# Summing the scan states by accumulating DMAs, and rounding the attention weights on ScalarE, in a fused decoder layer

## The chip, the cores and the metric

The kernel runs on one core of one Trainium2 chip. The metric is the device time of one execution in microseconds (us). Before the change the median of three runs is 708.8 us (707.52 to 709.82). A core has a matrix engine (TensorE, PE), a vector engine (VectorE, DVE), an activation engine (ScalarE, ACT), a general engine (GpSimd, POOL) and a queue engine (SyncE, SP) that issues transfers. The engines run side by side and wait for one another by semaphores.

## The reference, cut to what matters

Four sequences of 256 tokens (1024 tokens), width 256. Three blocks, each followed by a layer norm: attention with 16 heads of 128, a state-space scan with 16 states that is gated by the attention result, and a mixture of experts with a shared expert.

```python
x = layernorm(x + attention(x, W_Q, W_K, W_V, W_O))       # 16 heads, causal
# scan block, on ctx, gated by x; u, dt, B, C come from ctx
def step(state, inp):
    d, b, c, u = inp
    dA = exp(d[..., None] * A)
    state = state * dA + (d * u)[..., None] * b[:, None, :]
    y = einsum('bdn,bn->bd', state, c)                    # sum over the 16 states n
    return state, y
y = y + D * u;  y = y * silu(x)
x = layernorm(x + y)
x = layernorm(x + experts(x) + shared_expert(x))
```

## The kernel before

One function, `decoder_layer`, writes an instruction stream for each engine by hand. fp32 matmuls are made of three rounded ones: every operand is split into a high part (`hi`, rounded to the matmul's input format) and a low part (`lo`, the rest), and `split_mm` adds hi·hi, lo·hi and hi·lo. The scan is independent of the attention up to the gate, so its 16 states are worked on beside the 16 heads.

The attention is a loop over 8 pairs of heads (`pair_pe`, `pair_act`, `pair_dve`, `pair_pool`, `pair_loads`; the first and the last pair stand outside the hardware loop, 6 are in it). A pair has two halves, i = 0 and 1, one head each. In a half PE does, in this order: the Q projection of the next head, the second half of the last head's output projection, four transposes of the attention weights of this head ("turn", L1079), the K projection of the next head, this head's context, the next head's scores, and the first half of this head's output projection. At the end of i = 1 come the values of the next two heads. All results but `acc` go through a ring of four PSUM banks. A bank is written again only when it has been read: ACT rounds it (`q_hi`, `pT_hi`, `k_hi`, `z_hi`, `v_hi`, all L515) and DVE then subtracts (`q_lo`, `pT_lo`, ... L743, L745) or, for scores, masks them (L783, L785). ACT computes the exponentials (L543, L545) and multiplies by the inverses that DVE makes (L792; L552, L554).

Each half also works on a state n of the scan, in two parts m = 0, 1 of 128 channels, 128x1024 elements each:
- ACT: `da` = exp(dt·A) (L559).
- POOL: `make_dbu` (L387), `dbu` = dtu times the broadcast row of B.
- DVE: `scan` (L798), then `times_c` (L804), which multiplies `state` in place by the broadcast row of C.
- POOL: `add_y` (L392), which adds `state` to `y`. The next scan of this part waits for it (`y_added`), since it overwrites `state`.

In DVE's order the scan (n, 1) stands between `k_lo` and `z_lo`, `times_c` (n, 1) after the masks, and the scan (n+1, 0) right after it: in i = 0 ahead of the next head's `q_lo`, in i = 1 ahead of the inverses of the last heads, on which the end of the pair depends.

POOL also splits the weights that the heads ahead need (`split`, L336 the high part, L338 the low part): in every half `wqk` (128x512) and `wo` (128x256), in i = 0 also `wv` (128x512). SP loads them into one raw buffer each. In SP's order (`pair_loads`) a half's loads of `wqk`, `wo` and `wv` stand behind the two broadcast loads of B and C of the half before, and these wait for `times_c` (n, 1) (`cmul`, L274). After the loop POOL computes the norm's small tiles (`norm_scale`), adds the last part of m = 0 to `y`, and DVE the last part of m = 1 (L914).

Of the kernel before, what the change touches and what calls it, by code (L numbers as in the profile page):

```python
# [63 lines left out]
def decoder_layer(nc, ins, out):  # L64
    with ExitStack() as ctx:
        def sb(name, shape, dt=F32):
            return ctx.enter_context(nc.sbuf_tensor(name, shape, dt))

        def sem(name):
            return ctx.enter_context(nc.semaphore(name))  # L70
# [48 lines left out]
        da = sb("da", [P, DM, BATCH, SEQ])  # L119
        dbu = sb("dbu", [P, DM, TOK])  # L120
        state = sb("state", [P, DM, TOK])

        stats = sb("stats", [P, NT, 6])
        mv = sb("mv", [P, NT, 2])
# [74 lines left out]
        quads = [sem("quads0"), sem("quads1")]  # L199
        bc_load = [sem("bc_load0"), sem("bc_load1")]  # L200
        da_done, dbu_done = sem("da_done"), sem("dbu_done")
        scanned, cmul, y_added = sem("scanned"), sem("cmul"), sem("y_added")
        y_last = sem("y_last")
        out_proj = sem("out_proj")
        ln_stat, ln_mv = sem("ln_stat"), sem("ln_mv")
# [112 lines left out]
        def _(pool):  # L318
# [15 lines left out]
            def split(raw, hi, lo, hi_sem, lo_sem, n):  # L334
# [2 lines left out]
                pool.wait_ge(hi_sem, n)  # L337
                pool.tensor_tensor(lo, raw, hi.bitcast(F32), ALU.subtract).then_inc(lo_sem, 1)  # L338

            pool.wait_ge(ld_wqk, 16)  # L340
            split(wqk_raw[:, :], wqk_hi[0][:, :], wqk_lo[0][:, :], wqk_h, wqk_s, 1)
            pool.wait_ge(ld_wv, 16)
# [16 lines left out]
            for m in range(DM):  # L359
                pool.wait_ge(u_done, m + 1)  # L360
                pool.tensor_scalar(y[:, m, :], u[:, m, :], chan[:, m, TAPS + 2:TAPS + 3], 1.0,
                                   ALU.mult, ALU.mult).then_inc(y_added, 1)

            def late_constants():
                pool.memset(mhalf[:, :], -0.5).then_inc(consts, 1)
# [22 lines left out]

            def add_y(n, m):
                pool.wait_ge(cmul, 2 * n + m + 1)  # L390
                pool.wait_ge(y_added, 2 * n + m + 1)
                pool.tensor_tensor(y[:, m, :], y[:, m, :], state[:, m, :], ALU.add).then_inc(y_added, 1)  # L392

            def pair_pool(p, first, last):
                for i in range(2):
                    a, n = 2 * p + i, 2 * p - 1 + i
                    if not first:
                        make_dbu(n + 1, i, 0)
                    if not last:

                        pool.wait_ge(filled, PRE_UNITS + PAIR_UNITS * p + HALF_UNITS * i + 1)
                        pool.wait_ge(ld_wqk, 16 * (a + 3))
                        split(wqk_raw[:, :], wqk_hi[i][:, :], wqk_lo[i][:, :], wqk_h, wqk_s, a + 3)
                    if not first:
                        add_y(n, 0)
                    if not (last and i == 1):

                        pool.wait_ge(filled, PRE_UNITS + PAIR_UNITS * p + HALF_UNITS * i + P_U + 1)
                        pool.wait_ge(ld_wo, 16 * (a + 2))
                        split(wo_raw[:, :], wo_hi[1 - i][:, :], wo_lo[1 - i][:, :], wo_h, wo_s, a + 2)  # L410
                    if i == 0 and not last:
                        pool.wait_ge(ld_wv, 16 * (p + 2))
                        split(wv_raw[:, :], wv_hi[:, :], wv_lo[:, :], wv_h, wv_s, p + 2)
                    if first and i == 0:

                        for m in range(DM):
                            quad = squares[2][:, m, :]
                            pool.wait_ge(squared[m], 3)
                            pool.tensor_scalar(quad, quad, 1.0, LP * LP * LP_QUADS[2][1], ALU.mult, ALU.add)\
                                .then_inc(quad_sum, 1)  # L420
                        for m in range(DM):
                            pool.wait_ge(quad_sum, m + 1)
                            pool.wait_ge(quads[m], 2)
                            pool.tensor_tensor(dt[:, m, :], dt[:, m, :], squares[2][:, m, :], ALU.mult)\
                                .then_inc(quads[m], 1)
                        for m in range(DM):
                            pool.wait_ge(dt_done, m + 1)
                            pool.tensor_tensor(dtu[:, m, :], dt[:, m, :], u[:, m, :], ALU.mult).then_inc(dtu_done, 1)
                            pool.wait_ge(dtu_done, m + 1)
                            make_dbu(0, 0, m)  # L430
                    elif first:
                        for m in range(DM):
                            make_dbu(1, 1, m)
                            add_y(0, m)
                    else:
                        make_dbu(n + 1, i, 1)
                        add_y(n, 1)
# [33 lines left out]

            for g in range(2):
                norm_scale(0, g)
            add_y(STATES - 1, 0)
            split_gate_up(0, 0)
            split_down(0, 0)
            for g in range(2):
# [18 lines left out]
        def _(act):  # L496
# [90 lines left out]
            def pair_act(p, first, last):  # L587
                for i in range(2):
                    base = PRE_UNITS + PAIR_UNITS * p + HALF_UNITS * i
                    gb = PRE_UNITS + HALF_UNITS * i  # L590
                    n = 2 * p - 1 + i
                    nxt = not (last and i == 1)
                    if last and i == 1:
                        pt, z = P_U - 2, Z_U - 4
                    else:
                        pt, z = P_U, Z_U
                    if nxt:
                        for c in range(NC):
                            hi_qk(q_hi, gb + Q_U + c, base + Q_U + c, c, QSCALE)
                    for b in range(BATCH):  # L600
                        hi(pT_hi[:, b, :], gb + pt + b, base + pt + b + 1, cols=3 * P)
                    if first and i == 0:
                        act.wait_ge(lp_const, len(LP_QUADS))
                        soft_square(0)
                    elif not first:
                        make_da(n, 1)
                    if nxt:
                        for c in range(NC):
                            hi_qk(k_hi, gb + K_U + c, base + K_U + c, c, 1.0)
                    if first and i == 0:  # L610
                        soft_square(1)
                    if not first:
                        make_da(n + 1, 0)
                    for c in range(NC):
                        hi_qk(z_hi, gb + z + c, base + z + c, c, 1.0)
                    if first and i == 1:
                        act.wait_ge(a_done, 1)
                        for m in range(DM):
                            make_da(0, m)
                    if first and i == 0:  # L620
                        soft_square(2)
                    if nxt:
                        exps(PRE_ATTN + PAIR_UNITS * p + HALF_UNITS * i + S_U)
                        normalise(2 * p + i + 1)
                    if first and i == 0:
                        soft_square(3)
                    if first and i == 1:
                        make_da(1, 0)
                if not last:
                    for t in range(4):  # L630
                        hi(v_hi[:, 2 * t:2 * t + 2, :].rearrange("p t e -> p (t e)"),
                           PRE_UNITS + V_U + t, PRE_UNITS + PAIR_UNITS * p + V_U + t + 1)
# [81 lines left out]
        def _(dve):  # L714
# [79 lines left out]
            def scan(n, m):  # L794
                dve.wait_ge(da_done, 2 * n + m + 1)
                dve.wait_ge(dbu_done, 2 * n + m + 1)
                dve.wait_ge(y_added, 2 * n + m + 1)
                dve.tensor_tensor_scan(state[:, m, :], da[:, m].rearrange("p b s -> p (b s)"), dbu[:, m, :], 0.0,  # L798
                                       ALU.mult, ALU.add).then_inc(scanned, 1)

            def times_c(n, i, m):
                dve.wait_ge(scanned, 2 * n + m + 3)
                dve.wait_ge(bc_load[i], 16 * (n - i) + 32)
                dve.tensor_tensor(state[:, m, :], state[:, m, :], c_all[:, i, :], ALU.mult).then_inc(cmul, 1)  # L804


            dve.wait_ge(ld_xres, 16)
# [102 lines left out]
            scan(STATES - 1, 1)  # L910
            times_c(STATES - 1, 1, 1)
            dve.wait_ge(cmul, 2 * STATES)
            dve.wait_ge(y_added, 2 * STATES)
            dve.tensor_tensor(y[:, 1, :], y[:, 1, :], state[:, 1, :], ALU.add).then_inc(y_last, 1)  # L914

            dve.wait_ge(y_last, 1)
            for t in (1, 3, 0, 2, 4, 5, 6, 7):
                b, m = t // DM, t % DM
                if t == 0:
                    dve.wait_ge(y_added, 2 * STATES + 1)  # L920
                dve.wait_ge(silu_z, t + 1)
                dve.tensor_tensor(y[:, m, b * SEQ:(b + 1) * SEQ], y[:, m, b * SEQ:(b + 1) * SEQ], silu_x1(t),
                                  ALU.mult).then_inc(gated, 1)
# [440 lines left out]
```

## Time and profile before

| | |
|---|---|
| median of 3 runs | 708.8 us |
| the profiled execution | 707.19 us, its span 705.5 us |
| PE, its weight loads | busy 85%, 74% |
| DVE, ACT, POOL | busy 65%, 50%, 66% |
| mean granted clock of PE | 0.925 |
| DMA | 55.02 MB, 28.3% of 16 engines' time |

A page of the profile gives the busy time of each engine, the span in 40 slices, the chain of work that ended last, and groups of instructions by line with what ended the idle time before them. Further views are asked of the trace: instructions in order of time, groups of instructions in a stretch, and sums of busy time between two times. The attention and the scan fill the first 421 us of the span, the gate, norms and routing the next 39 us, and the experts the last 245 us.

### The profile page before, as it was taken

To read this page: it belongs to the slowest core of one execution; us is meant where nothing else is said; L and a number is where in the kernel's file an instruction comes from. 1 tells how busy PE (TensorE), PEld (TensorE's weight loads), DVE (VectorE), ACT (ScalarE), POOL (GpSimd) and SP (SyncE) were. 2 spreads that over 40 slices of the span, in tenths; PEclk is the share of its full clock that TensorE was granted. 3 is DMA by queue.
4 is the path that set the end of the run, shared out by engine and by line. 5 is a ranking of instruction groups with operands and counts; after the bars stand their busy time and mean duration, and the time that the engine had idled before them with its cause. 6 is when DMAs were issued, how large, how long until landed. Compare 5 with 4: busy or idle time off the path is not lost.

```text
span 705.5 us, 11641 instructions
## 1 busy us (share of the span) xinstructions
PE 598.6 (85%) x3594; PEld 522.2 (74%) x3594; DVE 461.5 (65%) x816; ACT 349.2 (50%) x794; POOL 467.7 (66%) x371
## 2 busy tenths in 40 slices
PE   7787938799798799897987824879999999999995
PEld 4556837788787788787976723558888888888885
DVE  4656978979969789698796996533333344343334
ACT  5599445567657475675755714522223223222222
POOL 5923789775967849668685487136666666666663
PEclk9989979899999899999998965888999999999999
DMA  6060030232202322023121300044445455444431
GB/s 213 1 187 1 1 97 2 83 97 82 97 0 82 97 80 71 27 82 97 40 73 36 107 1 0 0 115 118 104 106 116 109 113 115 112 108 104 104 82 59
DMA packets 20513, 55.02 MB, mean 78 GB/s; under 512 B 2502, under 2 KB 5774, under 8 KB 20238
## 3 DMA queue, kind: packets, MB, share of 16 engines
q1 hardware_dynamic: 20494, 54.79, 28.3%
q8 instruction: 9, 0.15, 0.1%
q14 instruction: 10, 0.08, 0.0%
HBM read 52.65 MB, written 2.10 MB: 78 GB/s over the span
## 4 chain that ended last, share of the span: by engine, by line
PE 54%; DVE 17%; issue 14%; ACT 9%; POOL 3%; DMA 2%; DVEq 1%; ACTq 0%; SPq 0%; POOLq 0%
PE ring L1028 13%; PE ring L1029 12%; PE ring L1030 12%; DVE state L798 4%; PE acc L1029 4%; PE acc L1028 4%; PE acc L1030 4%; DVE state L804 2%; ACT prob L545 2%; ACT prob L543 2%; PE ring L1079 1%; ACT prob L554 1%; DMA w_blocks<-w_groups 1%; DVE z_lo L743 1%; ACT prob L552 1%
## 5 line engine op out<-in xcount | busy, mean ns | idle before, releaser
L1028 PE MATMUL ring<-xT_hi,wqk_hi 128*128 128x512 f32 x352 | 149.7, 425 | 41.3 <-DVE v_lo L743 30.8
L1029 PE MATMUL ring<-xT_lo,wqk_hi 128*128 128x512 f32 x352 | 145.6, 414 | 0.0
L1030 PE MATMUL ring<-xT_hi,wqk_lo 128*128 128x512 f32 x352 | 144.2, 410 | 0.0
L994 DVE TENSOR_TENSOR dbu<-da,ring 128x512 f32<-128x512 f32 x56 | 38.5, 688 | 139.9 <-PE ring L1030 139.9
L387 POOL TENSOR_TENSOR dbu<-dtu,bc 128x1024 f32<-128x1024 f32 x32 | 92.1, 2877 | 52.8 <-DMA bc<-bc_dram 26.3
L1028 PEld LDWEIGHTS ring<-xT_hi,wqk_hi 128*128 128x128 f32 x352 | 71.3, 203 | 61.0 <-DVE v_lo L743 28.2
L392 POOL TENSOR_TENSOR y<-y,state 128x1024 f32<-128x1024 f32 x31 | 99.4, 3207 | 16.9 <-DVE state L804 16.9
L798 DVE TENSOR_TENSOR_SCAN state<-da,dbu 128x1024 f32<-128x1024 f32 x32 | 106.1, 3315 | 0.3
L685 ACT ACTIVATE da<-ring 128x512 f32<-128x512 f32 x56 | 33.5, 598 | 117.1 <-PE ring L1030 117.1
L1030 PEld LDWEIGHTS ring<-xT_hi,wqk_lo 128*128 128x128 f32 x352 | 71.0, 202 | 16.3
L1029 PEld LDWEIGHTS ring<-xT_lo,wqk_hi 128*128 128x128 f32 x352 | 71.4, 203 | 13.1
L468 POOL TENSOR_TENSOR q_lo<-state,q_hi 128x512 fp32r<-128x512 f32 x28 | 36.2, 1294 | 51.9 <-ACT q_hi L692 51.9
L804 DVE TENSOR_TENSOR state<-state,bc 128x1024 f32<-128x1024 f32 x32 | 62.3, 1948 | 0.2
L468 POOL TENSOR_TENSOR k_lo<-state,k_hi 128x512 fp32r<-128x512 f32 x28 | 36.0, 1288 | 35.5 <-ACT k_hi L692 35.5
L1004 DVE TENSOR_TENSOR state<-dbu,bc 128x512 f32<-128x512 f32 x52 | 48.0, 922 | 3.9 <-DVE dbu L994 2.6
L1028 PE MATMUL ring<-k_hi,q_hi 128*128 128x128 f32 (+1 forms) x128 | 38.4, 300 | 6.4 <-DVE z_lo L743 6.0
L1079 PE MATMUL ring<-ident,prob 128*128 128x128 f32 x192 | 28.4, 280 | 16.8 <-DVE q_lo L745 14.7
L543 ACT ACTIVATE prob<-prob,smin 128x128 f32<-128x128 f32 x64 | 25.0, 391 | 31.0 <-DVE smin L785 31.0
L1028 PE MATMUL ring<-wv_hi,xT_hi 128*128 128x256 f32 x128 | 37.0, 289 | 3.9 <-DVE q_lo L745 3.9
L552 ACT ACTIVATE prob<-prob,sinv 128x128 f32<-128x128 f32 x64 | 25.0, 390 | 30.9 <-DVE sinv L792 30.9
L1028 PE MATMUL acc<-wo_hi,z_hi 128*128 128x256 f32 x128 | 37.4, 292 | 2.5 <-DVE z_lo L743 2.5
L338 POOL TENSOR_TENSOR wqk_lo<-prob,wqk_hi 128x512 fp32r<-128x512 f32 x28 | 36.1, 1290 | 2.3
(191 smaller groups left out, 1750.5 us busy)
## 6 DMA issues: line engine op xcount, KB each, us to landing
bc<-bc_dram SPq DMA_DIRECT2D x32, 512.0 KB, 4.8
bc<-w_blocks SPq DMA_DIRECT2D x26, 512.0 KB
prob<-in_wf SPq DMA_DIRECT2D x28, 384.0 KB, 4.9
wqk_raw<-in_wqk SPq DMA_DIRECT2D x16, 256.0 KB, 5.2
wv_raw<-in_wv SPq DMA_DIRECT2D x8, 256.0 KB, 5.3
wo_raw<-in_wo SPq DMA_DIRECT2D x16, 128.0 KB, 5.0
stage<-in_xT SPq DMA_DIRECT2D x1, 1024.0 KB, 7.2
x_res<-in_x SPq DMA_DIRECT2D x1, 1024.0 KB, 8.0
```

Source lines behind the costliest of these rows:

```text
L338: pool.tensor_tensor(lo, raw, hi.bitcast(F32), ALU.subtract).then_inc(lo_sem, 1)
L387: pool.tensor_tensor(dbu[:, m, :], dtu[:, m, :], b_all[:, i, :], ALU.mult).then_inc(dbu_done, 1)
L392: pool.tensor_tensor(y[:, m, :], y[:, m, :], state[:, m, :], ALU.add).then_inc(y_added, 1)
L468: pool.tensor_tensor(h_lo[i][:, s], hidw[:, s], h_hi[i][:, s].bitcast(F32), ALU.subtract)\
L543: act.activation(prob[:, b, 0:P], prob[:, b, 0:P], ACT.Exp, bias=smin[:, b, 0:1], scale=-1.0, accum_out=ssum[:, b, 0:1]).then_inc(exp_done, 1)
L798: dve.tensor_tensor_scan(state[:, m, :], da[:, m].rearrange("p b s -> p (b s)"), dbu[:, m, :], 0.0, ALU.mult, ALU.add).then_inc(scanned, 1)
L804: dve.tensor_tensor(state[:, m, :], state[:, m, :], c_all[:, i, :], ALU.mult).then_inc(cmul, 1)
L994: dve.tensor_tensor(hid[:, s], silu_g[:, s], bank(g0 + step * c + 1), ALU.mult).then_inc(hid_d, 1)
L1004: dve.tensor_tensor(hidw[:, s], hid[:, s], weights, ALU.mult).then_inc(hidw_d, 1)
L1028: pe.matmul(dst, lhs[0], rhs[0], start=start and n == 0, stop=False, skip_group_check=True)
L1029: pe.matmul(dst, lhs[0], rhs[1], start=False, stop=False, skip_group_check=True)
L1030: mm = pe.matmul(dst, lhs[1], rhs[0], start=False, stop=n == last, skip_group_check=True)
```

## The change

`cstate` is a name for the buffer `stage`, which is free during the pairs. `times_c` writes its product there instead of over `state`, so the scan waits for nobody's addition. `add_y` becomes a DMA that GpSimd issues and that adds `cstate` to `y` while it moves it. Each waits for the one before it on the same part, and so does `times_c` before it overwrites `cstate`. Only the last addition of m = 0 stays on GpSimd and that of m = 1 on VectorE. The high parts of `wqk`, `wo` and `wv` of the heads ahead are rounded by ScalarE, between its other work, and GpSimd keeps the subtraction. ScalarE now waits for the loads of these weights, ahead of `pT_hi` for `wqk`. The splits ahead of the pairs and in the experts' part stay as they were.

```diff
+        cstate = stage
...
+            def lo_part(raw, hi, lo, hi_sem, lo_sem, n):
+                pool.wait_ge(hi_sem, n)
+                pool.tensor_tensor(lo, raw, hi.bitcast(F32), ALU.subtract).then_inc(lo_sem, 1)
...
             def add_y(n, m):
                 pool.wait_ge(cmul, 2 * n + m + 1)
-                pool.wait_ge(y_added, 2 * n + m + 1)
-                pool.tensor_tensor(y[:, m, :], y[:, m, :], state[:, m, :], ALU.add).then_inc(y_added, 1)
+                pool.wait_ge(y_summed[m], 16 * n)
+                pool.nop(nofuse=True)
+                pool.dma_start(y[:, m, :], cstate[:, m, :], accum_op=ALU.add).then_inc(y_summed[m], 16)
...
                     if not last:
-                        pool.wait_ge(filled, PRE_UNITS + PAIR_UNITS * p + HALF_UNITS * i + 1)
-                        pool.wait_ge(ld_wqk, 16 * (a + 3))
-                        split(wqk_raw[:, :], wqk_hi[i][:, :], wqk_lo[i][:, :], wqk_h, wqk_s, a + 3)
+                        lo_part(wqk_raw[:, :], wqk_hi[i][:, :], wqk_lo[i][:, :], wqk_h, wqk_s, a + 3)
...
-            add_y(STATES - 1, 0)
+            pool.wait_ge(cmul, 2 * STATES - 1)
+            pool.wait_ge(y_summed[0], 16 * (STATES - 1))
+            pool.tensor_tensor(y[:, 0, :], y[:, 0, :], cstate[:, 0, :], ALU.add).then_inc(y_first, 1)
...
                     if nxt:
                         for c in range(NC):
                             hi_qk(q_hi, gb + Q_U + c, base + Q_U + c, c, QSCALE)
+                    if not last:
+                        act.wait_ge(ld_wqk, 16 * (a + 3))
+                        act.activation(wqk_hi[i][:, :], wqk_raw[:, :], ACT.Copy).then_inc(wqk_h, 1)
                     for b in range(BATCH):
                         hi(pT_hi[:, b, :], gb + pt + b, base + pt + b + 1, cols=3 * P)
+                    if nxt:
+                        act.wait_ge(ld_wo, 16 * (a + 2))
+                        act.activation(wo_hi[1 - i][:, :], wo_raw[:, :], ACT.Copy).then_inc(wo_h, 1)
+                    if i == 0 and not last:
+                        act.wait_ge(ld_wv, 16 * (p + 2))
+                        act.activation(wv_hi[:, :], wv_raw[:, :], ACT.Copy).then_inc(wv_h, 1)
...
             def scan(n, m):
                 dve.wait_ge(da_done, 2 * n + m + 1)
                 dve.wait_ge(dbu_done, 2 * n + m + 1)
-                dve.wait_ge(y_added, 2 * n + m + 1)
...
             def times_c(n, i, m):
                 dve.wait_ge(scanned, 2 * n + m + 3)
                 dve.wait_ge(bc_load[i], 16 * (n - i) + 32)
-                dve.tensor_tensor(state[:, m, :], state[:, m, :], c_all[:, i, :], ALU.mult).then_inc(cmul, 1)
+                dve.wait_ge(y_summed[m], 16 * n)
+                dve.tensor_tensor(cstate[:, m, :], state[:, m, :], c_all[:, i, :], ALU.mult).then_inc(cmul, 1)
```

## Rows read from the trace of the kernel before

**Rows 1.** The page's first part: busy time, share of the span, instructions.
```profile
PE 598.6 (85%) x3594; PEld 522.2 (74%) x3594; DVE 461.5 (65%) x816; ACT 349.2 (50%) x794; POOL 467.7 (66%) x371
```

**Rows 2.** Busy time between two times: window and length, then engines, PEclk, DMA share.
```profile
98.48:150.01 51.53, 43.95 (x265) 39.19 (x265) 46.23 (x75) 29.35 (x77) 40.09 (x21) 0.87 0.22 67
150.01:193.63 43.62, 37.72 (x265) 34.35 (x265) 38.71 (x73) 29.02 (x77) 35.07 (x19) 1.00 0.23 76
193.63:376.20 182.57, 158.20 (x1056) 142.86 (x1057) 155.64 (x289) 116.11 (x306) 135.96 (x73) 0.95 0.20 66
42.65:72.00 29.35, 24.37 (x138) 20.61 (x139) 19.28 (x43) 26.57 (x55) 11.76 (x10) 0.91 0.18 60
```

**Rows 3.** Groups of instructions by line, 130 to 400 us: busy, mean ns | idle before.
```profile
L392 POOL TENSOR_TENSOR y<-y,state 128x1024 f32<-128x1024 f32 x24 | 78.9, 3287 | 14.6 <-DVE state L804 14.6
L798 DVE TENSOR_TENSOR_SCAN state<-da,dbu 128x1024 f32<-128x1024 f32 x24 | 77.4, 3227 | 0.2
...
L804 DVE TENSOR_TENSOR state<-state,bc 128x1024 f32<-128x1024 f32 x24 | 44.5, 1854 | 0.0
```

**Rows 4.** DVE in order of time: start, length, line, operation, idle before.
```profile
100.14 5.72 DVE L798 TENSOR_TENSOR_SCAN state<-da,dbu 128x1024 f32<-128x1024 f32 x1
...
143.49 2.28 DVE L798 TENSOR_TENSOR_SCAN state<-da,dbu 128x1024 f32<-128x1024 f32 x1
...
257.49 1.22 DVE L804 TENSOR_TENSOR state<-state,bc 128x1024 f32<-128x1024 f32 x1
...
269.32 2.85 DVE L798 TENSOR_TENSOR_SCAN state<-da,dbu 128x1024 f32<-128x1024 f32 x1
...
276.63 4.53 DVE L798 TENSOR_TENSOR_SCAN state<-da,dbu 128x1024 f32<-128x1024 f32 x1
...
281.32 3.08 DVE L804 TENSOR_TENSOR state<-state,bc 128x1024 f32<-128x1024 f32 x1
```

**Rows 5.** POOL in order of time, two additions into y.
```profile
258.79 2.40 POOL L392 TENSOR_TENSOR y<-y,state 128x1024 f32<-128x1024 f32 x1 [2.09 <-DVE state L804]
...
278.97 4.35 POOL L392 TENSOR_TENSOR y<-y,state 128x1024 f32<-128x1024 f32 x1
```

**Rows 6.** PE in order of time: starts of two Q projections and of a K projection.
```profile
150.01 0.50 PE L1028 MATMUL ring<-xT_hi,wqk_hi 128*128 128x512 f32 x1 [0.78 <-DVE v_lo L743]
...
265.03 0.50 PE L1028 MATMUL ring<-xT_hi,wqk_hi 128*128 128x512 f32 x1
...
285.39 0.50 PE L1028 MATMUL ring<-xT_hi,wqk_hi 128*128 128x512 f32 x1 [3.75 <-DVE v_lo L743]
```

**Rows 7.** Busy time between two times, as in rows 2, in shorter stretches.
```profile
285.39:292.93 7.54, 7.35 (x37) 6.20 (x37) 3.73 (x7) 2.99 (x8) 5.88 (x5) 0.77 0.00 0
150.01:155.96 5.95, 5.76 (x37) 5.03 (x37) 3.74 (x7) 3.00 (x8) 5.59 (x4) 1.00 0.07 28
...
260.00:264.00 4.00, 2.72 (x21) 2.38 (x19) 4.00 (x3) 4.00 (x11) 1.19 (x1) 1.00 0.95 306
...
129.00:132.00 3.00, 3.00 (x8) 2.32 (x8) 2.86 (x4) 1.83 (x3) 3.00 (x2) 0.50 0.00 0
```

**Rows 8.** SP's issue of a wqk load, and such loads' time to landing.
```profile
260.03 0.33 SPq L261 DMA_DIRECT2D wqk_raw<-in_wqk  x1
...
DMA to landing us min/median/max: 4.8/5.1/5.4
```

**Rows 9.** ACT in order of time, around the end of a first half.
```profile
262.24 1.05 ACT L515 ACTIVATE q_hi<-ring 128x512 fp32r<-128x512 f32 x2
263.19 0.85 ACT L515 ACTIVATE pT_hi<-ring 128x384 fp32r<-128x384 f32 x2
```

**Rows 10.** DVE in order of time, the last pair's end.
```profile
408.03 2.15 DVE L804 TENSOR_TENSOR state<-state,bc 128x1024 f32<-128x1024 f32 x1
410.10 4.50 DVE L798 TENSOR_TENSOR_SCAN state<-da,dbu 128x1024 f32<-128x1024 f32 x1
414.64 3.18 DVE L804 TENSOR_TENSOR state<-state,bc 128x1024 f32<-128x1024 f32 x1
```

More of the change, by code:

```diff
@@ L201, in decoder_layer @@
         da_done, dbu_done = sem("da_done"), sem("dbu_done")
-        scanned, cmul, y_added = sem("scanned"), sem("cmul"), sem("y_added")
+        scanned, cmul, y_init = sem("scanned"), sem("cmul"), sem("y_init")
+        y_summed = [sem("y_summed0"), sem("y_summed1")]
+        y_first = sem("y_first")
         y_last = sem("y_last")
@@ L361, in _ @@
                 pool.tensor_scalar(y[:, m, :], u[:, m, :], chan[:, m, TAPS + 2:TAPS + 3], 1.0,
-                                   ALU.mult, ALU.mult).then_inc(y_added, 1)
+                                   ALU.mult, ALU.mult).then_inc(y_init, 1)
             def late_constants():
@@ L406, in pair_pool @@
                     if not (last and i == 1):
-                        pool.wait_ge(filled, PRE_UNITS + PAIR_UNITS * p + HALF_UNITS * i + P_U + 1)
-                        pool.wait_ge(ld_wo, 16 * (a + 2))
-                        split(wo_raw[:, :], wo_hi[1 - i][:, :], wo_lo[1 - i][:, :], wo_h, wo_s, a + 2)
+                        lo_part(wo_raw[:, :], wo_hi[1 - i][:, :], wo_lo[1 - i][:, :], wo_h, wo_s, a + 2)
                     if i == 0 and not last:
-                        pool.wait_ge(ld_wv, 16 * (p + 2))
-                        split(wv_raw[:, :], wv_hi[:, :], wv_lo[:, :], wv_h, wv_s, p + 2)
+                        lo_part(wv_raw[:, :], wv_hi[:, :], wv_lo[:, :], wv_h, wv_s, p + 2)
                     if first and i == 0:
@@ L431, in pair_pool @@
                     elif first:
+                        pool.wait_ge(y_init, DM)
                         for m in range(DM):
@@ L596, in pair_act @@
                         pt, z = P_U, Z_U
+                    a = 2 * p + i
                     if nxt:
@@ L912, in _ @@
             dve.wait_ge(cmul, 2 * STATES)
-            dve.wait_ge(y_added, 2 * STATES)
-            dve.tensor_tensor(y[:, 1, :], y[:, 1, :], state[:, 1, :], ALU.add).then_inc(y_last, 1)
+            dve.wait_ge(y_summed[1], 16 * (STATES - 1))
+            dve.tensor_tensor(y[:, 1, :], y[:, 1, :], cstate[:, 1, :], ALU.add).then_inc(y_last, 1)
             dve.wait_ge(y_last, 1)
@@ L919, in _ @@
                 if t == 0:
-                    dve.wait_ge(y_added, 2 * STATES + 1)
+                    dve.wait_ge(y_first, 1)
                 dve.wait_ge(silu_z, t + 1)
```

## The prediction

> **What bounds the kernel now.** I read the page's busy times first [rows 1]: PE leads with 85%, GpSimd has 66%, and no engine is full. So I looked at stages. The experts' part is not touched. In the attention loop I took busy sums over whole pairs of heads, from one start of the pair's Q projection to the next [rows 2]: 51.53 us for the first, 43.62 for the second, and 182.57 for the next four, 45.64 each. In these four PE is busy 87% and DVE 85%, and neither is the bound by itself: they hand the ring's banks to each other, and a pair lasts as long as its longest waits.
>
> Then the groups by line [rows 3], and the same instructions in order of time. A scan takes 3227 ns on average, but 2.28 us when it goes alone and 4.53 when it meets a GpSimd addition [rows 4, 5]; `times_c` takes 1.22 or 3.08 us, the GpSimd addition 2.40 alone and 4.35 beside DVE. Two instructions that both read two SBUF operands, one on DVE and one on GpSimd, pass one after the other: 4.53 is close to 2.28 + 2.40. So GpSimd's work costs DVE time, and where DVE is late PE waits. The reader is to see one such wait in each pair: the scan of 276.63 delays the inverses, these ScalarE's normalising and `v_hi`, and PE stands 3.75 us before the next Q projection [rows 6]. After that wait its granted clock is at the lower level (1.2 GHz) for a while, and the stretch from the Q to the K projection lasts 7.54 us, at mean clock 0.77. In the one pair whose last scan was not disturbed (143.49, 2.28 us) the wait was 0.78, the clock stayed at 2.4 GHz, and the same stretch took 5.95 us [rows 4, 6, 7].
>
> **The change, part by part.** All sums are against the profiled execution, 707.19 us (span 705.5, 1.7 around it); it is 1.6 us below the median of 708.8, and I carry the difference over unchanged.
>
> 1. Additions leave GpSimd. 30 of its 31 go; each had 3287 ns on average. GpSimd's own time is worth nothing, since it is idle a quarter of the loop [rows 2]; what counts is DVE. Per pair: the scan of 269.32 goes from 2.85 to 2.28, -0.6; that of 276.63 from 4.53 to 2.28, -2.25; and with the shorter wait the Q stretch keeps its clock, 7.54 to 5.95, -1.6 [rows 4, 7]. The disturbed scan at the end of the first half gives nothing, since `q_lo` and `pT_lo` behind it have to wait for ScalarE anyway, which comes to them at 262.24 and 263.19 [rows 9]. The `times_c` of 281.32 gives nothing either: `v_hi` is later. That makes -4.45 a pair.
>
> 2. High parts on ScalarE. A copy of 128x512 there costs about 0.53 us (two in 1.05 [rows 9]), 128x256 about 0.3. In the loop most of it lies in gaps in which ScalarE waits for PE or DVE. Ahead of the loop it doesn't: from 42.65 to 72 us ScalarE is busy 91% [rows 2], and the softplus chain goes through it. Three 512-copies and one of 256 count in full there: +1.8 us once. If half of it were covered, +0.9.
>
> 3. The new wait, in the second half of a pair. `wqk_hi` stands on ScalarE behind `q_hi` and ahead of `pT_hi`, and waits for the load. That load stands on SP behind the loads of B and C, which wait for `times_c` (n, 1) of the first half. It was issued at 260.03 and takes 5.1 us to land [rows 8], so 265.1; ScalarE is there at 263.2 [rows 9]. Before the change it is GpSimd that takes this load, and nobody is held by that. Queued behind the waiting ScalarE instruction are `pT_hi`, then `pT_lo` on DVE and the K projection on PE. From landing: 0.6 for the copy, then 0.43 for the first `pT_hi` (two in 0.85 [rows 9]), about as much for its `pT_lo`, and 0.3 for the hand-overs, so it starts at about 266.85 instead of 265.03 [rows 6]: +1.8. PE has then stood for over 3 us with only transposes between, and I expect the lower clock in the K projection as it was at 129 to 132 in the first pair, where half of 3 us was lost [rows 7]: +1.5. In the first half of a pair the load has some 10 us to spare, in the first pair's first half and the last pair it isn't there: the wait comes 6 times (pairs 1 to 6 of 0 to 7).
>
> 4. The accumulating DMA in the way of that load. Let x be the time that it adds. The addition (n, 1) is released by the same `times_c` as the loads of B and C, and all 16 engines are 95% busy from 260 to 264 with these loads [rows 7]: 1408 KB (512 each for B and C, 256 for `wqk`, 128 for `wo`) in about 4.3 us. No row shows an accumulating DMA or one issued by GpSimd. From below, x is 0, if it starts late or fits between. The nearest row is the loads themselves: 512 KB at their pace is 1.6 us. As it reads two operands and writes one, twice that, 3.1 us, may be paid; more if the adding itself is slow. I take 1.6, the pace of the nearest row, and keep 0 and 3.1 for the range. Its issue on GpSimd, priced between 0 and the 2.40 us of the addition that it replaces, is covered by GpSimd's idle time.
>
> The Trainium skill ("DMA: Bandwidth & Descriptors", section "Issuing engines are not separate DMA queues") states that transfers issued by any engine run on the same 16 DMA engines and interleave, which speaks against this change at just this place. By the fit in that page's section on the SWDGE path, an estimate, 512 KB would hold the engines for 1.2 us, and the sum below would be 2.4 us lower. No run here shows it yet.
>
> **The sum.** A loop pair like the four: -4.45 + 1.8 + 1.5 + x = -1.15 + x. Four of them: -4.6 + 4x. The second pair had the fast Q stretch already: +0.45 + x. The first is 7.9 us longer than the second; 3.4 of this is one scan of 5.72 us ahead of its `q_lo` [rows 4], the rest the clock behind it. It would come to the new length of a loop pair, plus 2 to 3 us for the slow start that it keeps: -4.8 + x. Before the loop: +1.8. In the last pair the Q stretch: -1.6. Its end is DVE's alone, `times_c` 2.15 to 1.22, scan 4.50 to 2.28, `times_c` 3.18 to 1.22 [rows 10]: -5.1, all of which moves the norms and the gate forward. Together -13.85 + 6x, with x = 1.6: -4.3 us. Profiled 702.9, median 704.5 us.
>
> **Rivals.**
> A. The transfer decides, and the kernel gets slower. Mechanism: the accumulation takes much more of the 16 engines than a copy, so B, C and `wqk` land late and ScalarE stands with PE behind it. From x = 2.3 nothing is gained, and from 2.7 it is measurably slower. At x = 4 it is +10 us, 719; at 5, 725. For it: the loads fill the engines at 95% in just these 4 us, and nothing bounds the price from above. Against it: no row shows a transfer slower than its bytes.
> B. The late load costs little. If the additions start after the loads have passed (GpSimd needs time to issue them) x is near 0, and if PE's clock holds, the 1.5 goes too: -14 to -22 us, 687 to 695. For it: the clock stayed high over a wait of 0.78 us. Against: the wait to come is over 3 us, as long as that before 285.39.
> C. The change doesn't free DVE: issuing on GpSimd disturbs scans as the additions did, or the multiplications that stay there (`make_dbu` and the low parts) meet the scans instead. In the loop the gain of 2.85 a pair falls to 1 or so: with x = 1.6 some +2 to +6 us, 711 to 715. Against it: `make_dbu` (n, 1) will start when scan (n, 1) ends, beside masks that read PSUM, and (n, 0) at the landing of B, when the scan is over.
>
> **How the numbers follow.** A difference of 0.3%, 2.1 us, is about what a measurement of this kernel can tell from no change. My forecast, with x from 0.8 to 3: 0.47, that is 699 to 713. A: 0.25. B: 0.14. C: 0.14. From 0.47, 0.34 lies more than 2.1 us below 708.8 (x up to 1.9), 0.07 within, 0.06 above; of C a third is within and the rest slower. Faster 0.34 + 0.14 + 0.03 from small x in C = 0.51; same 0.07 + 0.04 + 0.03 from A's near end = 0.14; slower 0.35. For 8 in 10 the range takes in most of B and A's near half: 692 to 720. The likeliest case alone is 699 to 713.
>
> **What would show it.** Right: scans at 2.28 us in the loop and `times_c` at 1.22; PE's wait ahead of the Q projection down from 3.75 to under 2 and its clock 1.0 behind it; ScalarE waiting in each second half for the DMA of `wqk_raw`, 1.9 us + x; the K projection at 0.5 clock after it. Wrong: no such wait (B), landing of `wqk_raw` over 8 us after its issue (A, where 5.1 + 1.6 is my value), scans still above 3 us (C), or DVE waiting for `y_summed`, which I hold to be clear by some 10 us.

## The result, and the profile after

| | before | after |
|---|---|---|
| median | 708.2 us, 4 runs (706.57 to 709.82) | 721.3 us, 4 runs (720.36 to 722.11) |
| profiled execution, its span | 707.19, 705.5 us | 720.36, 718.6 us |
| mean granted clock of PE | 0.925 | 0.914 |

After stands to before as 1.0185 [1.0154, 1.0215] (ratio of the times, with its 95% interval): the kernel is 13 us slower. The forecast was 704.5, the range 692 to 720, so the time lies outside, on the side of rival A.

The page of the changed kernel, first the busy times that answer to [rows 1], then the DMA queues, the chain that ended last, and transfers with their median time from issue to landing:

```profile
PE 598.8 (83%) x3594; PEld 521.4 (73%) x3594; DVE 418.0 (58%) x816; ACT 363.8 (51%) x830; POOL 357.8 (50%) x335
...
q1 hardware_dynamic: 20494, 54.79, 29.4%
q0 software_dynamic: 4320, 15.73, 11.3%
...
PE 47%; DVE 15%; issue 12%; DMA 11%; ACT 8%; POOL 4%; SPq 1%; DVEq 1%; ACTq 0%; POOLq 0%
PE ring L1044 12%; PE ring L1045 10%; PE ring L1046 10%; DMA wqk_raw<-in_wqk 7%; PE acc L1046 4%; PE acc L1045 4%; PE acc L1044 4%; DVE state L813 3%; DVE stage L820 2%; DVE pT_lo L759 1%; ACT prob L558 1%; DMA y<-stage 1%; DMA w_blocks<-w_groups 1%; ACT prob L560 1%; ACT pT_hi L521 1%
...
bc<-bc_dram SPq DMA_DIRECT2D x32, 512.0 KB, 6.1
y<-stage POOLq DMA_DIRECT2D x30, 512.0 KB, 6.3
...
wqk_raw<-in_wqk SPq DMA_DIRECT2D x16, 256.0 KB, 8.5
```

DVE is busy for 43 us less and GpSimd for 110 us less, and the time went up. What the change was to relieve, it did relieve. New in the chain is the load of `wqk_raw`, which alone holds 7% of the span, some 50 us. The additions' queue (q0) moves 15.73 MB and takes 11.3% of the span on 16 engines, 81 us, or 2.7 us for each of its 30 transfers.

Waits between 130 and 420 us of the changed kernel (engine, line, what it waited for: us in total, times, longest):

```profile
POOL dbu L394 <- DMA bc<-bc_dram: 76.0, 13, 7.9
...
DVE pT_lo L759 <- ACT pT_hi L521: 41.9, 13, 6.0
...
PE ring L1044 <- DVE pT_lo L759: 36.9, 13, 6.0
ACT wqk_hi L609 <- DMA wqk_raw<-in_wqk: 34.2, 6, 5.8
```

Read from the last line upward. ScalarE waits for the load six times, 5.8 us at most; DVE waits as long for ScalarE's `pT_hi`, and PE for DVE's `pT_lo`. One late transfer passes through three engines. GpSimd's 76 us for B and C are harmless, since no one stands behind it at once.

The same place in order of time, one second half of a pair (start, length, engine, line, operation, idle before and what ended it); only the lines of this chain:

```profile
266.50 0.88 POOL L400 DMA_DIRECT2D y<-stage  x1 [2.58 <-DVE stage L820]
...
267.25 0.33 SPq L264 DMA_DIRECT2D wqk_raw<-in_wqk  x1
...
276.36 0.63 ACT L609 ACTIVATE wqk_hi<-wqk_raw 128x512 fp32r<-128x512 f32 x1 [5.85 <-DMA wqk_raw<-in_wqk]
...
277.40 1.95 DVE L759 TENSOR_TENSOR pT_lo<-ring,pT_hi 128x384 fp32r<-128x384 f32 x4 [6.04 <-ACT pT_hi L521]
278.01 0.80 PE L1044 MATMUL ring<-xT_hi,wqk_hi 128*128 128x512 f32 x1 [5.98 <-DVE pT_lo L759]
...
290.35 2.28 DVE L813 TENSOR_TENSOR_SCAN state<-da,dbu 128x1024 f32<-128x1024 f32 x1
...
296.86 0.50 PE L1044 MATMUL ring<-xT_hi,wqk_hi 128*128 128x512 f32 x1 [1.49 <-DVE v_lo L759]
```

GpSimd starts to issue the addition at 266.50, among SP's loads: B is issued at 266.14, C at 266.67 and `wqk` at 267.25. The load of `wqk` is there at 276.36: 9.1 us, where [rows 8] have 5.1. The scan at the end of the pair is at 2.28 us, and PE's wait before the next Q projection is 1.49 where [rows 6] had 3.75.

Stretches of the changed kernel, as in [rows 2] and [rows 7] (window and length; busy PE, weight loads, DVE, ACT, POOL; PEclk; DMA share; GB/s). First 2 us steps over the wait and behind it, then the pairs, from one start of the Q projection to the next: the first, the second, and the next four together.

```profile
268.00:270.00 2.00, 1.95 (x17) 1.72 (x16) 1.29 (x1) 2.00 (x7) 0.00 (x0) 1.00 1.06 227
270.00:272.00 2.00, 1.06 (x6) 0.62 (x6) 1.29 (x2) 0.51 (x2) 0.00 (x0) 1.00 0.99 214
272.00:274.00 2.00, 0.03 (x1) 0.00 (x0) 0.00 (x0) 0.00 (x0) 0.87 (x1) 1.00 1.05 242
274.00:276.00 2.00, 0.00 (x0) 0.00 (x0) 0.00 (x0) 0.00 (x0) 1.46 (x1) 0.51 0.70 198
278.00:280.00 2.00, 1.99 (x5) 1.60 (x6) 2.00 (x4) 1.84 (x4) 0.33 (x1) 0.50 0.00 0
...
101.36:152.97 51.61, 42.47 (x264) 37.48 (x264) 36.26 (x75) 31.20 (x82) 20.23 (x15) 0.88 0.51 116
152.97:200.97 48.00, 39.47 (x264) 35.58 (x264) 32.62 (x73) 31.03 (x82) 18.34 (x13) 0.93 0.48 111
200.97:394.81 193.84, 159.24 (x1057) 143.28 (x1057) 130.62 (x289) 124.58 (x326) 73.52 (x52) 0.92 0.46 108
```

While PE, DVE and ScalarE stand still from 272 to 276 us, the DMA engines are full to 274 and at 0.70 after that: the wait is for transfers under way, not for one that was issued late. Behind it PE's granted clock is 0.50, the level of 1.2 GHz. A loop pair lasts 193.84 / 4 = 48.5 us, where it was 45.6.

### The profile page after: what moved, and what is told of

It reads as the page before. It is cut to its first block, busy times and chain, and to the rows that moved or that the text cites. A ratio compares the mean times of both kernels' runs of the same rounds, so it can differ in the third digit from the quotient of the medians.

```text
span 718.6 us, 11629 instructions
## 1 busy us (share of the span) xinstructions
PE 598.8 (83%) x3594; PEld 521.4 (73%) x3594; DVE 418.0 (58%) x816; ACT 363.8 (51%) x830; POOL 357.8 (50%) x335
## 3 DMA queue, kind: packets, MB, share of 16 engines
q0 software_dynamic: 4320, 15.73, 11.3%
## 4 chain that ended last, share of the span: by engine, by line
PE 47%; DVE 15%; issue 12%; DMA 11%; ACT 8%; POOL 4%; SPq 1%; DVEq 1%; ACTq 0%; POOLq 0%
PE ring L1044 12%; PE ring L1045 10%; PE ring L1046 10%; DMA wqk_raw<-in_wqk 7%; PE acc L1046 4%; PE acc L1045 4%; PE acc L1044 4%; DVE state L813 3%; DVE stage L820 2%; DVE pT_lo L759 1%; ACT prob L558 1%; DMA y<-stage 1%; DMA w_blocks<-w_groups 1%; ACT prob L560 1%; ACT pT_hi L521 1%
## 5 line engine op out<-in xcount | busy, mean ns | idle before, releaser
L394 POOL TENSOR_TENSOR dbu<-dtu,bc 128x1024 f32<-128x1024 f32 x32 | 80.5, 2516 | 130.3 <-DMA bc<-bc_dram 76.0
L813 DVE TENSOR_TENSOR_SCAN state<-da,dbu 128x1024 f32<-128x1024 f32 x32 | 78.4, 2451 | 0.1
L759 DVE TENSOR_TENSOR pT_lo<-ring,pT_hi 128x384 fp32r<-128x384 f32 x64 | 31.2, 549 | 42.2 <-ACT pT_hi L521 42.1
L472 POOL TENSOR_TENSOR k_lo<-state,k_hi 128x512 fp32r<-128x512 f32 x28 | 36.0, 1288 | 34.2 <-ACT k_hi L708 34.2
L400 POOL DMA_DIRECT2D y<-stage x30 | 26.4, 879 | 51.6 <-DVE stage L820 51.6
L820 DVE TENSOR_TENSOR stage<-state,bc 128x1024 f32<-128x1024 f32 x32 | 43.1, 1348 | 2.0 <-DMA y<-stage 1.9
L1045 PE MATMUL ring<-wv_lo,xT_hi 128*128 128x256 f32 x128 | 37.4, 292 | 0.0
```

What stands on the lines that cost most here:

```text
L394: pool.tensor_tensor(dbu[:, m, :], dtu[:, m, :], b_all[:, i, :], ALU.mult).then_inc(dbu_done, 1)
L472: pool.tensor_tensor(h_lo[i][:, s], hidw[:, s], h_hi[i][:, s].bitcast(F32), ALU.subtract)\
L759: dve.tensor_tensor(dst, bank(g)[:, 0:cols], hi_part.bitcast(F32), ALU.subtract).then_inc(bank_read, 1)
L820: dve.tensor_tensor(cstate[:, m, :], state[:, m, :], c_all[:, i, :], ALU.mult).then_inc(cmul, 1)
L1045: pe.matmul(dst, lhs[0], rhs[1], start=False, stop=False, skip_group_check=True)
```

## The experiments

Two theories stood. T1: the addition and the load of `wqk` meet on the DMA engines, and the new wait on ScalarE carries that to PE. T2: one part of the change is bad by itself (ScalarE's wait for a load behind `times_c`, or the accumulating transfers), whatever the other does. The edits are against the changed kernel, if nothing else is said. e1 to e4 ran beside a kernel before at 707.6 us, e5 to e8 beside one at 706.5, and the changed kernel beside one at 708.2; each ratio is against its own, so differences between medians of different groups are good to 1 or 2 us.

**Each part alone.** e1_dma_only keeps the accumulating DMAs and gives the high parts back to GpSimd.

```diff
-                        lo_part(wqk_raw[:, :], wqk_hi[i][:, :], wqk_lo[i][:, :], wqk_h, wqk_s, a + 3)
+                        pool.wait_ge(filled, PRE_UNITS + PAIR_UNITS * p + HALF_UNITS * i + 1)
+                        pool.wait_ge(ld_wqk, 16 * (a + 3))
+                        split(wqk_raw[:, :], wqk_hi[i][:, :], wqk_lo[i][:, :], wqk_h, wqk_s, a + 3)
...
-                        act.wait_ge(ld_wqk, 16 * (a + 3))
-                        act.activation(wqk_hi[i][:, :], wqk_raw[:, :], ACT.Copy).then_inc(wqk_h, 1)
```

> The changed kernel with the high parts of wqk, wo and wv back on GpSimd; the sums stay accumulating DMAs. Theory 1 (the loss is ScalarE's wait for the wqk load, ahead of pT_hi, 5.85 us in six second halves, with PE's lower clock behind it): no such wait, each loop pair about 7 us shorter than the 48 to 49 us of the changed kernel, 41 to 42.5 us, and 670 to 690 us in all. Theory 2 (the accumulating DMAs cost the time in another way, by late B and C rows or by GpSimd's issue): it stays within 5 us of 721. Both expect scans at 2.3 us.

Measured: 693.0 us, 0.9807 [0.976, 0.9854]. Waits of GpSimd, and transfers from 240 to 330 us, in this kernel:

```profile
POOL dbu L394 <- DMA bc<-bc_dram: 65.3, 12, 5.7
```

```profile
y<-stage POOLq DMA_DIRECT2D x8, 512.0 KB, 6.8
wqk_raw<-in_wqk SPq DMA_DIRECT2D x4, 256.0 KB, 8.7
```

The load is as late as in the changed kernel, 8.7 us, and the kernel is 14.5 us faster than before, because GpSimd, not ScalarE, waits for it. It gained 3 us less than the least that I had expected: the multiplications and splits that stay on GpSimd still meet DVE (the scans average 2.6 us).

e2_hi_only is the kernel before with the high parts on ScalarE alone.

```diff
+                        act.wait_ge(ld_wqk, 16 * (2 * p + i + 3))
+                        act.activation(wqk_hi[i][:, :], wqk_raw[:, :], ACT.Copy).then_inc(wqk_h, 1)
...
-                        split(wqk_raw[:, :], wqk_hi[i][:, :], wqk_lo[i][:, :], wqk_h, wqk_s, a + 3)
+                        lo_part(wqk_raw[:, :], wqk_hi[i][:, :], wqk_lo[i][:, :], wqk_h, wqk_s, a + 3)
```

> The kernel before with only the high parts moved to ScalarE; the sums stay additions on GpSimd. Theory 1: the wqk load lands 5.1 us after its issue, as before, ScalarE waits about 1.9 us for it in six second halves, PE's clock falls behind it, and the disturbed scans stay: some 3.3 us a pair and 2 to 3 us ahead of the loop, 720 to 732 us. Theory 2: the high parts are harmless, 703 to 712 us.

Measured: 700.0 us, 0.9888 [0.9843, 0.9933], faster where I had expected at least 12 us slower. In order of time, in one second half of a pair of this kernel:

```profile
217.10 0.63 ACT L601 ACTIVATE wqk_hi<-wqk_raw 128x512 fp32r<-128x512 f32 x1 [1.78 <-DMA wqk_raw<-in_wqk]
...
218.76 0.50 PE L1036 MATMUL ring<-xT_hi,wqk_hi 128*128 128x512 f32 x1 [1.54 <-DVE pT_lo L751]
...
223.20 0.28 PE L1036 MATMUL ring<-pT_hi,v_hi 128*128 128x256 f32 x1
```

The same K projection in steps of 2 us (columns as in the stretches above), and below it where the K projection of 265.03 [rows 6] ends in the kernel before:

```profile
218.76:220.76 2.00, 2.00 (x6) 1.66 (x7) 2.00 (x4) 1.84 (x4) 1.47 (x2) 0.69 0.00 0
220.76:222.76 2.00, 2.00 (x6) 1.56 (x5) 1.24 (x2) 0.60 (x1) 1.37 (x1) 0.50 0.00 0
```

```profile
267.89 0.28 PE L1028 MATMUL ring<-pT_hi,v_hi 128*128 128x256 f32 x1
```

And GpSimd and DVE at the end of that pair of e2:

```profile
226.99 2.45 POOL L391 TENSOR_TENSOR dbu<-dtu,bc 128x1024 f32<-128x1024 f32 x1 [2.52 <-DVE state L806]
231.53 4.32 POOL L396 TENSOR_TENSOR y<-y,state 128x1024 f32<-128x1024 f32 x1 [2.08 <-DVE state L812]
```

```profile
231.37 2.29 DVE L806 TENSOR_TENSOR_SCAN state<-da,dbu 128x1024 f32<-128x1024 f32 x1
```

Two things are to be seen. First, ScalarE waits 1.8 us for the load, as my step 3 had it for x = 0, and PE then waits 1.54. PE's first K matmul takes 0.50 us, not the 0.80 of the changed kernel, but the clock falls right behind it, to 0.50. From its first matmul to the first one of the context (`pT_hi`, `v_hi`) this K projection takes 4.44 us, and 4.44 or 4.45 in all six second halves, where the one before takes 2.86 (265.03 to 267.89): 1.6 us for the clock, step 3's +1.5. So e2 comes close to the prediction's loop pair with x = 0: four of its pairs, from the K projection of 174.55 to that of 352.00, last 44.4 us each, and the sum gives 45.64 - 1.15 = 44.5.

Second, the scan that took 4.53 us before [rows 4] takes 2.29, though the GpSimd addition is still there. It is this part of my expectation for e2 that was wrong. GpSimd of the kernel before, around that scan of 276.63, and DVE's instruction ahead of the scan show why:

```profile
267.05 1.59 POOL L336 TENSOR_SCALAR wqk_hi<-wqk_raw 128x512 fp32r<-128x512 f32 x1
...
275.50 3.51 POOL L387 TENSOR_TENSOR dbu<-dtu,bc 128x1024 f32<-128x1024 f32 x1
278.97 4.35 POOL L392 TENSOR_TENSOR y<-y,state 128x1024 f32<-128x1024 f32 x1
```

```profile
275.49 1.22 DVE L804 TENSOR_TENSOR state<-state,bc 128x1024 f32<-128x1024 f32 x1
```

The scan met `make_dbu`, already running since 275.50 because GpSimd was behind, and not the addition, which began at 278.97. (`make_dbu` takes 3.51 us here instead of 2.45, since `times_c` had started at 275.49, just ahead of it.) With the high parts gone from GpSimd `make_dbu` is through by 229.44, the scan starts first (231.37), and it is the addition of 231.53 that pays: 4.32 us. In these rows the one of two such instructions that starts first keeps its length against the other, and the other is held. The Trainium skill ("SBUF — State Buffer", section "SBUF: two separate sides") states this rule, that the first to start keeps the shared ports for its whole instruction; these rows agree, with 2.29 beside 4.32.

**The transfer's price.** e4_plain_copy lets the DMAs copy instead of add, with the same bytes, order and waits; only the issue on GpSimd is shorter, 0.59 us instead of 0.88. It leaves the sum out: `y` lacks the start value and all states but the last.

```diff
-                pool.dma_start(y[:, m, :], cstate[:, m, :], accum_op=ALU.add).then_inc(y_summed[m], 16)
+                pool.dma_start(y[:, m, :], cstate[:, m, :]).then_inc(y_summed[m], 16)
```

> The changed kernel in which GpSimd's 30 DMAs copy cstate over y and don't add, so y lacks all states but the last and its start: bytes written and issue are the same. If the adding is what costs (two reads for one write), the wqk load lands 6.5 to 7.5 us after its issue instead of 9.1, and the kernel takes 706 to 713 us. If any 512 KB of GpSimd's queue cost that much, 9 us and 721 us as with the adding.

Measured: 710.4 us, 1.0058 [1.0032, 1.0085]. The additions' queue on the page, transfers from 240 to 330 us, and ScalarE's waits over the whole span:

```profile
q0 software_dynamic: 4320, 15.73, 5.5%
```

```profile
wqk_raw<-in_wqk SPq DMA_DIRECT2D x3, 256.0 KB, 7.2
```

```profile
ACT wqk_hi L609 <- DMA wqk_raw<-in_wqk: 23.6, 6, 4.0
```

The same 15.73 MB take 5.5% of 707.4 us, 1.3 us a transfer, half of what they take when adding. The load lands after 7.2 us, against 5.1 before and 9.1 in the changed kernel: x is 2.1 with a copy and 4.0 with an addition. The six waits of ScalarE come to 34.2 us in the changed kernel and to 23.6 here, 10.6 less, and the two kernels differ by 10.9.

**The same transfers, not at the same time.** e5_add_after_load issues the addition (n, 1) of a first half only when the load of `wqk` has landed. The second half's addition stays where it was.

```diff
                         make_dbu(n + 1, i, 1)
+                        if not last:
+                            pool.wait_ge(ld_wqk, 16 * (a + 3) + (16 if i == 0 else 0))
                         add_y(n, 1)
```

> The changed kernel, but in the first half of a pair GpSimd issues the addition (n, 1) only when the next wqk load has landed; all bytes, queues and ScalarE's place for the copy stay. Theory 1 (the addition's transfer beside the loads delays wqk by 4 us): wqk lands 5.1 to 5.5 us after its issue, ScalarE waits 1.9 us instead of 5.85, and the time falls by 6 times 4 us and by what the lower clock took, to 686 to 699 us. Theory 2 (the amount of DMA traffic costs, wherever it lies): 715 to 722 us.

Measured: 699.8 us, 0.9913 [0.9884, 0.9942], 0.8 over the upper edge of what T1 expected. Waits of ScalarE and GpSimd between 130 and 420 us, the load of `wqk` in two stretches (250 to 270 us, which has the one of a first half's end, and 270 to 290), and K projections in order of time, the clock over their first 2 us below:

```profile
ACT wqk_hi L611 <- DMA wqk_raw<-in_wqk: 9.2, 5, 2.2
POOL y L400 <- DMA wqk_raw<-in_wqk: 45.2, 5, 9.5
```

```profile
wqk_raw<-in_wqk SPq DMA_DIRECT2D x1, 256.0 KB, 5.0
...
wqk_raw<-in_wqk SPq DMA_DIRECT2D x1, 256.0 KB, 8.5
```

```profile
218.53 0.80 PE L1046 MATMUL ring<-xT_hi,wqk_hi 128*128 128x512 f32 x1 [1.84 <-DVE pT_lo L761]
...
263.57 0.50 PE L1046 MATMUL ring<-xT_hi,wqk_hi 128*128 128x512 f32 x1 [1.86 <-DVE pT_lo L761]
...
218.53:220.53 2.00, 2.00 (x5) 1.61 (x6) 2.00 (x4) 1.84 (x4) 2.00 (x2) 0.50 0.86 164
263.57:265.57 2.00, 2.00 (x9) 1.66 (x10) 2.00 (x4) 2.00 (x5) 2.00 (x2) 1.00 0.86 164
```

With the same bytes and one more wait on GpSimd, 21.5 us come back. The load that ScalarE waits for lands after 5.0 us, where it took 5.1 before the change; the next one, which still has an addition beside it, after 8.5. ScalarE's wait is what it is without the DMAs, 9.2 / 5 = 1.8 us. PE's clock is kept through the K projection behind one of the six waits (263.57; it takes 2.85 us) and lost behind five (4.33 to 5.29 us).

e3_early_loads leaves the additions where they are and moves the loads: SP issues those of the next half's `wqk`, `wo` and `wv` as soon as their buffers are free, ahead of the wait for `times_c` and of B and C.

```diff
+                    if more_qk[i]:
+                        load_qk(a + 3)
+                    if more_o[i]:
+                        load_o(a + 2)
+                    if i == 0 and more_v:
+                        load_v(p + 2)
...
                         sp.wait_ge(cmul, 2 * n + 2)
                         load_bc(n + 2, 1 - i)
```

> The changed kernel with one thing moved: SP issues the loads of wqk, wo and wv for the next half ahead of its wait for times_c and the loads of B and C. Theory 1: ScalarE finds wqk landed, no wait; a loop pair 41 to 43 us, 672 to 690 us in all. Theory 2: the engines are as full as before, so 715 to 722 us.

Measured: 680.2 us, 0.9603 [0.9557, 0.965], faster than both kernels. Transfers from 240 to 330 us, and ScalarE in order of time:

```profile
y<-stage POOLq DMA_DIRECT2D x8, 512.0 KB, 7.2
wqk_raw<-in_wqk SPq DMA_DIRECT2D x4, 256.0 KB, 2.9
```

```profile
234.02 0.62 ACT L623 ACTIVATE wqk_hi<-wqk_raw 128x512 fp32r<-128x512 f32 x1
```

The load lands in 2.9 us, well before it is needed, and `wqk_hi` starts without idle time. The additions take as long as after the change (7.2 us to landing), and nobody on the path waits for them.

**Is it the early loads alone?** The same move of the loads with the high parts on GpSimd (e6), on the kernel before (e7), and on e2 (e8). The diffs are those of e3, e1 and e2.

> Accumulating DMAs, high parts on GpSimd, and weight loads issued early. In the kernel with the DMAs alone (693.0 us) nobody waits for the weights on the way that sets the end, so theory 1 expects no gain from early loads, 688 to 695 us, and 8 to 15 us above the version with the high parts on ScalarE (680.2). If moving the high parts brought nothing and only the early loads did, 678 to 684 us.

> The kernel before with the weight loads issued early and nothing else. GpSimd takes these loads long after they land, so theory 1 expects no change, 704 to 711 us. If the order of the loads is worth something by itself, through earlier or later B and C rows, it moves by more than 5 us.

> High parts on ScalarE and early loads, additions still done by GpSimd. The version without early loads took 700.0 us with ScalarE waiting 1.9 us in each second half; without that wait theory 1 expects 684 to 692 us. What is left to the 680.2 us of the version with accumulating DMAs is what the DMAs bring. If the DMAs brought the whole gain of that version, 698 to 702 us.

| median us, ratio | loads behind B and C | loads early |
|---|---|---|
| neither part | 707.6 / 706.5 (before) | e7: 702.9, 0.9944 [0.992, 0.9968] |
| high parts on ScalarE | e2: 700.0, 0.9888 [0.9843, 0.9933] | e8: 692.3, 0.9796 [0.9734, 0.9858] |
| accumulating DMAs | e1: 693.0, 0.9807 [0.976, 0.9854] | e6: 685.7, 0.9714 [0.9677, 0.9751] |
| both | after: 721.3, 1.0185 [1.0154, 1.0215] | e3: 680.2, 0.9603 [0.9557, 0.965] |

I had expected no less than 704 from e7; early loads are worth some 4 us by themselves, in part since the first pair starts sooner. e6 came out 2 us under its span and only 5.5 us above e3, where I had expected 8 to 15; e8 at the top of its own (684 to 692). The K projections of e8 are back at 2.9 us, but its scans average 2.9 us, where those of e2 average 2.6, which may be why it gained no more; that wasn't followed. The cell to look at is the lower left one of the table. With loads early the parts are worth 17.2 (DMAs) and 10.6 us (high parts) alone and 22.7 together, 5 less than their sum. With loads late they are worth 14.5 and 7.6 alone, and together they cost 13. T2 falls: neither part is bad by itself. The loss is their meeting at one load, and it is gone when either the load (e3) or the addition (e5) moves away.

## Why the prediction was wrong

The measured terms of the sum, from the windows above against [rows 2], and the prediction's with its x at 1.6 and at 4.0:

| stretch | forecast, x = 1.6 | with x = 4.0 | measured |
|---|---|---|---|
| before the first pair's Q projection | +1.8 | +1.8 | +2.9 (98.48 to 101.36) |
| first pair | -3.2 | -0.8 | +0.1 |
| second pair | +2.1 | +4.5 | +4.4 |
| the next four | +1.8 | +11.4 | +11.3 |
| last pair and all behind it | -6.7 | -6.7 | -5.5 (the rest of 13.2) |
| sum | -4.3 | +10.2 | +13.2 |

**The step that failed is step 4: the size of x, 1.6 forecast, 4.0 measured.** The mechanism, its place and its count (six) were right; the price was taken from the pace of the loads, the nearest row, which is of another kind of transfer. Two errors are in it. A copy between SBUF buffers issued by GpSimd, at the same place, already delays the load by 2.1 us instead of 1.6 (e4), and adding nearly doubles that. My upper bound of 3.1, two operands at the loads' pace, was also too low. The estimate of 1.2 us that I had made from the fit in the Trainium skill ("DMA: Bandwidth & Descriptors", section "Anatomy of one DMA — SWDGE (gpsimd) path") lay further off still, though it is near the 1.3 us for which a copy takes the engines. That page's rule that transfers of all issuers interleave on the same 16 engines (section "Issuing engines are not separate DMA queues") agrees with the landing of `wqk`, 5.1 us before and 9.1 after.

With x at 4.0 my sum gives 719 us for the median, which is what rival A states; its sign, mechanism and size held, and the chance of 0.25 was too small for a price that no row bounded from above. The 3 us between my sum at x = 4.0 and the measured one are the start, the first pair and the end, each out by about 1. They were not followed further.

Point by point:

- Step 1, what DVE gains: the scan at the end of the pair is 2.28, `times_c` 1.22, PE's wait before Q 1.49, as forecast. But the reason was half wrong. What had stretched the scan of 276.63 was `make_dbu`, pushed late by all of GpSimd's work ahead of it; e2 frees the same scan by taking away some 2 us of high parts and no addition. That gain was credited to the DMAs alone, and step 2 gave the high parts no gain at all. With both parts the scan is at 2.28 us either way; in e2 it made my expectation wrong by 20 us. The opening paragraph of the prediction has the same error: it sets 4.53 beside 2.28 + 2.40, the addition's length, where the scan's partner was `make_dbu`.
- Step 2, the copies ahead of the loop: +1.8 forecast, +2.9 measured. The loop's first Q projection starts at 101.36 here, and over the profiles of all the kernels at 98.8 to 102.1 with the high parts on ScalarE (six, mean 100.7) and at 97.6 to 99.7 without (four, mean 98.5): +2.2 by the means. The size was about right.
- Step 3, the wait: 5.85 us at the most (5.7 on average), which is 1.9 + 4.0. The slow K projection (clock 0.50) is there, as forecast, and it is there in e2 too, after waits of PE of only 1.32 to 1.87 us. It costs 1.6 us a pair in e2 and 1.8 on average in the changed kernel (4.17 to 5.28 us for the K projection instead of 2.86), where I had 1.5. So this part comes with ScalarE's wait for the load, also at x = 0.
- B, a load that costs little: no. The additions don't start after the loads but between them.
- C, that issuing on GpSimd disturbs DVE: no. The issue takes 0.88 us, thirty times, and the scans from 130 to 400 us average 2283 ns, `times_c` 1214. DVE's wait for `y_summed` came to 1.9 us in all.

The dose bears the mechanism out. ScalarE's mean wait in a second half is none in e3, 1.8 us in e5, 3.9 in e4 and 5.7 after the change, and the times are 680.2, 699.8, 710.4 and 721.3 us. From e5 on, a us of wait costs 5 to 6 us of kernel, about its six occurrences. From e3 to e5 it costs more, 19.6 us for 6 x 1.8 = 10.8. The clock is the likely rest: the six K projections behind the waits take 25.7 us together in e5 and 17.2 in e3. That isn't shown apart from two other differences: in e5 the loads of the other halves land late (8.5 us), and its scans are longer (2.5 against 2.4 us on average).

## What to carry to other kernels

When work is moved off a busy engine onto the DMA engines, ask first what else is under way on them in those microseconds, and who waits for it; the engine that the work leaves may not be the one that matters. When an instruction with a wait is put into an engine's order ahead of what the bound engine waits for, first give its load slack: here the same two edits are worth +13 us (after against before) or -23 us (e3 against e7), by the place of three loads in SP's order. And for a transfer with arithmetic, don't price it by its bytes at the pace of a copy.

## What the runs showed that I had not expected

- An accumulating DMA of 512 KB from SBUF to SBUF takes the 16 engines for 2.7 us, a copy of the same for 1.3, and each delays a load beside it by more than that, 4.0 and 2.1 us. Why more than its own time isn't settled by these runs.
- Issuing it costs GpSimd 0.88 us, a copy 0.59.
- PE's clock: behind waits of 1.32 to 1.87 us (e2, six of them) the first K matmul still takes 0.50 to 0.59 us, but the mean granted clock is 0.57 to 0.70 over the first 2 us of the K projection and 0.50 to 0.58 over the next 2, and it takes 4.44 or 4.45 us instead of 2.86. Behind waits of 3.96 us and more (e4 and the changed kernel) it is 0.50 over the first 2 us already. In e5 it is kept behind one wait of 1.86 us and lost behind 1.72, 1.84, 1.94, 2.10 and 2.38, so there the length of the wait alone doesn't decide it. The length of one matmul doesn't show the clock; the clock over the next few us does.
- Between a scan on DVE and a GpSimd instruction it is the order of their starts that says which one is stretched, in the rows around 276.63 before and 231.37 in e2. There the backlog of GpSimd, and not the presence of the addition, set the loss of the scan.
